# The second group's bias added on VectorE, and low parts made on GpSimd

## The diff under test

For group 1 the four bias matmuls go. One bias matmul fills `cond_ps[0]` during group 0's y, ScalarE copies it to SBUF (`bias_all`, in the place of `conv_raw[:, 0]`), and VectorE adds it to each finished bank of cond(1), writing `cond32` in SBUF (in the place of group 1's half of `x1`, whose load now waits until the low parts of cond are made). The high and low parts of cond(1) are then made from `cond32`. GpSimd makes `conv_lo`, the edge weights' low parts and the four chunks of `down_lo`, which VectorE made before. On ScalarE gelu(0, 2) comes ahead of the first two chunks of `down_hi`, and gelu(0, 3) ahead of the other two; on VectorE `bias_group(1)` comes ahead of the first two residuals.

```diff
@@ -130,6 +130,8 @@
         gelu_sb = s32
         main32, h32 = x_sb[:, 0:TG, :], x_sb[:, TG:NT, :]
         z32, edge32 = mask_sb, mask_sb
+
+        cond32, bias_all = x1[:, 1], conv_raw[:, 0, :]
         wq_sb = h32[:, 0, :]
         mix_prod = s32[:, 2:4, :].rearrange("p a (u o k) -> p (a u) o k", o=C, k=KC)
         agg_terms = s32[0:B, 0, 0:C * KC].rearrange("b (o k) -> b o k", k=KC)
@@ -180,7 +182,8 @@
         w2_hi0_ok = sem("w2_hi0_ok")
         mlp_mm, mlp_gelu = sem("mlp_mm"), sem("mlp_gelu")
         soft, att_exp_ok, att_mm, att_rows_ok = sem("soft"), sem("att_exp_ok"), sem("att_mm"), sem("att_rows_ok")
-        agg_step, bias_ok = sem("agg_step"), sem("bias_ok")
+        agg_step, bias_ok, bias_mm = sem("agg_step"), sem("bias_ok"), sem("bias_mm")
+        bias_all_ok, cond_sum = sem("bias_all_ok"), sem("cond_sum")
         ctx_mm, ctx_step, ctx_w_ok = sem("ctx_mm"), sem("ctx_step"), sem("ctx_w_ok")
         keys_mm, keys_ok = sem("keys_mm"), sem("keys_ok")
         mix_step, mix_ok = sem("mix_step"), sem("mix_ok")
@@ -278,6 +281,7 @@
             regroup(0, 2)
             regroup(0, 3)
 
+            sp.wait_ge(cond_lo, 2 * Q)
             load_x1(1)
             sp.wait_ge(cond_mm, 2 * Q)
             sp.dma_start(wq_sb, wq).then_inc(wq_in, 16)
@@ -307,6 +311,14 @@
         @block.gpsimd
         def _(pool):
             nc.gpsimd.memset(ones, 1.0).then_inc(ones_ok, 1)
+            pool.wait_ge(conv_hi_ok, 2)
+            nc.gpsimd.tensor_tensor(conv_lo[:, :], conv_raw[:, 0, :], conv_hi[:, 0, :].bitcast(F32), ALU.subtract).then_inc(conv_lo_ok, 1)
+            for g in range(NG):
+                nc.gpsimd.tensor_tensor(edge_w2[0:2 * ER, g].rearrange("p g s o -> p (g s o)"), conv_raw[0:2 * ER, 1, :],
+                                        conv_hi[0:2 * ER, 1, :].bitcast(F32), ALU.subtract).then_inc(conv_lo_ok, 1)
+            for d in range(Q):
+                pool.wait_ge(down_hi_ok, d + 1)
+                nc.gpsimd.tensor_tensor(down_lo[:, d, :], down_raw[:, d, :], down_hi[:, d, :].bitcast(F32), ALU.subtract).then_inc(down_ok, 1)
 
         @block.scalar
         def _(act):
@@ -326,10 +338,12 @@
                 nc.scalar.copy(s_hi[:, q, :], s32[:, q, :]).then_inc(s_hi_ok, 1)
 
             def hi_of_cond(g, q):
-                act.wait_ge(cond_mm, g * Q + q + 1)
                 if g:
+                    act.wait_ge(cond_sum, q + 1)
                     act.wait_ge(y_mm, Q)
-                nc.scalar.copy(cond_hi_sb[:, q, :], cond_ps[q][:, :]).then_inc(cond_hi, 1)
+                else:
+                    act.wait_ge(cond_mm, q + 1)
+                nc.scalar.copy(cond_hi_sb[:, q, :], cond32[:, q, :] if g else cond_ps[q][:, :]).then_inc(cond_hi, 1)
 
             def gelu(g, n):
                 c = CHUNKS[n]
@@ -428,13 +442,16 @@
             gelu(0, 0)
             gelu(0, 1)
             context_weights(slice(3 * ER, P), ctx_lo)
+            act.wait_ge(bias_mm, 1)
+            act.wait_ge(conv_lo_ok, 1)
+            nc.scalar.copy(bias_all, cond_ps[0][:, :]).then_inc(bias_all_ok, 1)
+            gelu(0, 2)
+            read_edge(0)
             act.wait_ge(down_in, 16)
             hi_of_weight(down_raw, down_hi, down_hi_ok, (0, 1))
-            gelu(0, 2)
-            read_edge(0)
-            hi_of_weight(down_raw, down_hi, down_hi_ok, (2, 3))
             gelu(0, 3)
             read_edge(Q - 1)
+            hi_of_weight(down_raw, down_hi, down_hi_ok, (2, 3))
             for q in range(Q):
                 hi_of_cond(1, q)
             hi_of_edge(0)
@@ -501,7 +518,8 @@
 
             def lo_of_cond(g, q):
                 dve.wait_ge(cond_hi, g * Q + q + 1)
-                nc.vector.tensor_tensor(cond_lo_sb[:, q, :], cond_ps[q][:, :], cond_hi_sb[:, q, :].bitcast(F32), ALU.subtract).then_inc(cond_lo, 1)
+                cond = cond32[:, q, :] if g else cond_ps[q][:, :]
+                nc.vector.tensor_tensor(cond_lo_sb[:, q, :], cond, cond_hi_sb[:, q, :].bitcast(F32), ALU.subtract).then_inc(cond_lo, 1)
 
             def residual(g, n):
                 c = CHUNKS[n]
@@ -651,21 +669,18 @@
             nc.vector.tensor_tensor(ctx_lo[:, :, :], ctx32[:, :, :], ctx_hi[:, :, :].bitcast(F32), ALU.subtract).then_inc(ctx_step, 1)
             dve.wait_ge(s_lo_ok, Q)
             mix_terms(1)
+            bias_group(1)
             residual(0, 0)
             residual(0, 1)
             mix_sums(1)
-            bias_group(1)
             residual(0, 2)
-            dve.wait_ge(conv_hi_ok, 2)
-            nc.vector.tensor_tensor(conv_lo[:, :], conv_raw[:, 0, :], conv_hi[:, 0, :].bitcast(F32), ALU.subtract).then_inc(conv_lo_ok, 1)
-            for g in range(NG):
-                nc.vector.tensor_tensor(edge_w2[0:2 * ER, g].rearrange("p g s o -> p (g s o)"), conv_raw[0:2 * ER, 1, :],
-                                        conv_hi[0:2 * ER, 1, :].bitcast(F32), ALU.subtract).then_inc(conv_lo_ok, 1)
             residual(0, 3)
-            lo_of_weight(down_raw, down_hi, down_lo, down_hi_ok, down_ok, (0, 1))
+            dve.wait_ge(bias_all_ok, 1)
+            for q in range(Q):
+                dve.wait_ge(cond_mm, Q + q + 1)
+                nc.vector.tensor_tensor(cond32[:, q, :], cond_ps[q][:, :], bias_all, ALU.add).then_inc(cond_sum, 1)
             for q in range(Q):
                 lo_of_cond(1, q)
-            lo_of_weight(down_raw, down_hi, down_lo, down_hi_ok, down_ok, (2, 3))
             second_edge(0)
             lo_of_edge(0)
             lo_of_main(0)
@@ -737,19 +752,28 @@
 
             def cond(g):
 
-                pe.wait_ge(bias_ok, g + 1)
+                if g == 0:
+                    pe.wait_ge(bias_ok, 1)
+                    for q in range(Q):
+                        pe.matmul(cond_ps[q][:, :], ones_r[:, :], bias_rhs[:, g, :], start=True, stop=False)
+                else:
+                    pe.wait_ge(bias_all_ok, 1)
+                pe.wait_ge(mix_ok, g + 1)
+                pe.wait_ge(x_in[g], 16 * TG)
                 for q in range(Q):
                     if g:
                         pe.wait_ge(cond_lo, q + 1)
-                    pe.matmul(cond_ps[q][:, :], ones_r[:, :], bias_rhs[:, g, :], start=True, stop=False)
-                pe.wait_ge(mix_ok, g + 1)
-                pe.wait_ge(x_in[g], 16 * TG)
-                for q in range(Q):
                     for u in range(TG):
                         t = g * TG + u
                         dst = cond_ps[q][:, :].rearrange("p (o b) -> p o b", b=BG)[:, :, u * BT:(u + 1) * BT]
-                        mm = pe.matmul(dst, x_sb[:, t, q * P:(q + 1) * P], mix[:, t], start=False, stop=u == TG - 1)
+                        mm = pe.matmul(dst, x_sb[:, t, q * P:(q + 1) * P], mix[:, t], start=g > 0, stop=g > 0 or u == TG - 1)
                     mm.then_inc(cond_mm, 1)
+
+            def bias_rows():
+
+                pe.wait_ge(bias_ok, 2)
+                pe.wait_ge(cond_lo, 1)
+                pe.matmul(cond_ps[0][:, :], ones_r[:, :], bias_rhs[:, 1, :], start=True, stop=True).then_inc(bias_mm, 1)
 
             def y_terms(c, q, lhs, rhs, first=False, last=False):
                 return pe.matmul(y_ps[c][:, :], lhs[:, q, c * P:(c + 1) * P], rhs[:, q, :], start=first, stop=last)
@@ -919,6 +943,8 @@
                         pe.wait_ge(s_lo_ok, q + 1)
                     y_terms(c, q, s_lo, cond_hi_sb)
             for n, c in enumerate(CHUNKS):
+                if n == 3:
+                    bias_rows()
                 for q in range(Q):
                     if n == 0:
                         pe.wait_ge(cond_lo, q + 1)
```

## The program it belongs to

```python
def reference(x, emb, ...):
    # x: 32 x 32 x 512; emb: 32 x 128
    h = gelu(emb @ W0 + b0); h = gelu(h @ W1 + b1)
    att = softmax(h @ W2 + b2)                       # 32 x 8
    agg_w = einsum('bk,koi->boi', att, weight)
    agg_b = att @ bias_k                             # 32 x 32
    cond = einsum('boi,bih->boh', agg_w, x) + agg_b[:, :, None]
    s = einsum('ds,td->st', w1, w2) * sparse_mask    # 512 x 512
    x = x + gelu(cond @ s + b2)
    # grouped convolution, 9 taps, 4 groups, plus a context term and a bias
    z = conv(x) + einsum('nd,od->no', emb, c_weight)[:, :, None] + bias
    # a base matmul plus a routed low-rank term over 8 experts
    coeffs = softmax(mean(z) @ Wq.T @ keys.T / sqrt(128))
    h = einsum('bsi,eir->bser', z, lora_down)
    return x + z @ W_org.T + einsum('be,bser,ero->bso', coeffs, h, lora_up)
```

## Baseline

| | before |
|---|---|
| time, median of 3 runs | 130.34 us (130.32 to 131.2) |
| the profiled execution | 131.45 us, span 129.6 us |
| granted TensorE clock | 1.00 |
| TensorE busy | 126.1 us (97%) |
| VectorE busy | 91.0 us (70%) |
| ScalarE busy | 52.0 us (40%) |
| GpSimd busy | 0.4 us |
| chain of waits, TensorE's share | 97% |

### Profiler output for the unedited kernel

The page is one execution under the profiler, slowest core; times in us unless marked ns, Lnnn a source line. Parts: engine busy times, 40 slices in busy tenths (PEclk is TensorE's granted clock), DMA queues, the critical chain, the costliest instruction groups (busy, mean ns, idle before and its releaser), DMA issues.

```text
span 129.6 us, 1649 instructions
## 1 busy us (share of the span) xinstructions
PE 126.1 (97%) x620; PEld 105.4 (81%) x620; DVE 91.0 (70%) x150; ACT 52.0 (40%) x89; POOL 0.4 (0%) x5
## 2 busy tenths in 40 slices
PE   6999999999999999999999999999999999999992
PEld 6877889888898878888788887888887888898891
DVE  4547999988999969999799994699901853002231
ACT  4159507999757573682505750250001430000000
POOL 1000000000000000000000000000000000000000
PEclk9999999999999999999999999999999999999999
DMA  4999999933899892052997000000260000000232
GB/s 133 298 392 348 402 349 404 416 154 79 215 240 277 280 366 85 0 126 63 251 207 162 0 0 0 0 0 0 95 233 0 0 0 0 0 0 5 92 143 89
DMA packets 14423, 19.14 MB, mean 148 GB/s; under 512 B 9136, under 2 KB 9808, under 8 KB 13520
## 3 DMA queue, kind: packets, MB, share of 16 engines
q1 hardware_dynamic: 14320, 18.53, 45.1%
q10 hardware_dynamic: 96, 0.51, 1.4%
HBM read 14.84 MB, written 4.19 MB: 147 GB/s over the span
## 4 chain that ended last, share of the span: by engine, by line
PE 97%; DVE 0%; POOLq 0%; issue 0%
PE bank L736 14%; PE bank L735 14%; PE bank L734 14%; PE bank L730 10%; PE bank L755 8%; PE bank L816 6%; PE bank L817 6%; PE bank L822 6%; PE bank L751 6%; PE bank L727 3%; PE bank L800 2%; PE bank L792 2%; PE bank L797 1%; PE bank L796 1%; PE bank L803 1%; PE bank L744 1%
## 5 line engine op out<-in xcount | busy, mean ns | idle before, releaser
L589 DVE TENSOR_TENSOR x<-bank,x 128x512 f32<-128x512 f32 x7 | 4.6, 686 | 14.9 <-PE bank L736 14.9
L735 PE MATMUL bank<-s_hi,cond_lo_sb 128*128 128x512 f32 (+1 forms) x36 | 13.2, 366 | 0.0
L734 PE MATMUL bank<-s_hi,cond_hi_sb 128*128 128x512 f32 (+1 forms) x36 | 13.2, 366 | 0.0
L735 PE MATMUL bank<-z_hi_sb,ffn_lo 128*128 128x512 f32 (+1 forms) x36 | 13.2, 365 | 0.0
L736 PE MATMUL bank<-z_lo_sb,ffn_hi 128*128 128x512 f32 (+1 forms) x36 | 13.2, 365 | 0.0
L736 PE MATMUL bank<-s_lo,cond_hi_sb 128*128 128x512 f32 (+1 forms) x36 | 13.2, 365 | 0.0
L734 PE MATMUL bank<-z_hi_sb,ffn_hi 128*128 128x512 f32 (+1 forms) x36 | 13.2, 365 | 0.0
L816 PE MATMUL bank<-z_hi_sb,down_hi 128*128 128x512 f32 x32 | 12.8, 400 | 0.0
L817 PE MATMUL bank<-z_hi_sb,down_lo 128*128 128x512 f32 x32 | 12.5, 390 | 0.0
L543 DVE STREAM_TRANSPOSE mask_sb<-bank 128x512 f32<-128x512 f32 x8 | 7.9, 1067 | 3.6 <-PE bank L803 3.6
L375 ACT CAST z_hi_sb<-mask_sb 128x512 fp32r<-128x512 f32 x8 | 5.0, 620 | 11.6 <-DVE mask_sb L543 11.6
(11 more groups left out here) (125 smaller groups left out, 248.9 us busy)
## 6 DMA issues: line engine op xcount, KB each, us to landing
x_sb<-in_x SPq DMA_DIRECT2D x8, 256.0 KB, 7.2
x<-in_x_t SPq DMA_DIRECT2D x2, 1024.0 KB, 7.9
spilled<-x SPq DMA_DIRECT2D x8, 256.0 KB, 3.2
x_sb<-spilled SPq DMA_DIRECT2D x8, 256.0 KB, 4.6
out<-x SPq DMA_DIRECT2D x7, 256.0 KB, 2.5
w_raw<-in_attn_w SPq DMA_DIRECT2D x4, 256.0 KB, 4.9
w_raw<-in_attn_w2t SPq DMA_DIRECT2D x4, 256.0 KB, 5.1
mask_sb<-in_mask SPq DMA_DIRECT2D x2, 512.0 KB, 7.0
```

The costliest lines, as they stand in the source:

```text
L734: pe.matmul(dst, lhs_hi, rhs_hi, start=first, stop=False)
L735: pe.matmul(dst, lhs_lo, rhs_hi, start=False, stop=False)
```

## Timing with the edit

Slower: a run takes 1.7% more time than it did.

| | before | after |
|---|---|---|
| time, median | 130.39 us (130.32 to 131.2) | 132.97 us (132.15 to 133.2) |
| ratio to before | | 1.0172, 95% interval 1.0111 to 1.0233 |
| span of the profiled execution | 129.6 us | 131.0 us |
| TensorE, share of the chain of waits | 97% | 69% |
| GpSimd busy | 0.4 us | 10.2 us |

The kernel became slower by 1.1 to 2.3%, and its time lies outside the range that was given. A ratio is formed from single runs and not from the medians (here 132.97 / 130.39 = 1.020), and it leaves out four runs in a slower state: two with ScalarE's order put back, one with the late start of GpSimd, and one of the kernel before.

The account below looks back on a forecast made before the run. TensorE was taken to bound the kernel throughout (97% of the span). From 130.34 us, 0.69 saved on bias matmuls, 0.35 added for a returning wait and 0.2 for collisions gave 130.2 us, range 129.4 to 131.4.

Parts of the forecast that it names:

- Three bias matmuls of 0.23 us saved, 0.69 us in all, with 0.3 to 0.4 us given back at cond's last high part: TensorE, group 2's bias matmuls: one of four stays, saving 0.69 us; a wait of 0.3 to 0.4 us returns.
- GpSimd's work costs nothing if it is only slow: GpSimd's low parts: slowness alone is free, as the convolution wants them near 43.9 us, the down weights at 54.2.
- 0.2 us for collisions of GpSimd with VectorE: GpSimd operations holding up VectorE's, delaying the second group's high and low parts: 0.2 us counted in the likeliest case.
- The way to slower that the prediction named: Collisions delay VectorE by two GpSimd operations of some 1 us ahead of cond's parts: 132.0 us; slower by over 1%: 0.14.
- The new low parts of cond as the operations that collide: VectorE's low parts of cond, read from SBUF and no longer PSUM, were where contention with GpSimd would bear.
- Additions that follow cond's matmuls bank by bank: VectorE, between cond and its high part: 0.62 us apiece, last matmul's result at 38.2 us, addition ending near 38.9.
- VectorE as a whole is no busier: VectorE's total load: three operations of 0.68 to 0.64 us and four low parts leave, four additions come.

## Looking back

### Why the prediction was wrong

The main cause: GpSimd's two edge subtractions held up two tiny VectorE operations, the high and low part of the context term, which took 2.20 us in place of 0.40. These stand ahead of mix of group 1 in VectorE's queue, and ScalarE waits for them ahead of its first gelus. So mix, the third gelu and the fourth came 1.8 to 1.9 us late, and the last residual of group 0 came 1.4 us late. From it the delay reached TensorE in two ways: the additions for cond(1) stand behind it on VectorE, so TensorE waited 1.24 us for cond's first high part; and it is spilled and read back for conv(0), where the last 0.40 us were lost.

TensorE's time from the load of group 0's third y chunk to the first down matmul (the stretch) shows it: 25.70 us before and 27.44 after. With down_lo's subtractions cut to 8 columns, so that only this collision was left, the stretch was 27.44 us again and the kernel took 1.0153 of before. With all of GpSimd's subtractions cut to 8 columns the stretch was 25.37 us and the kernel took 0.9969 of before.

- **Three bias matmuls of 0.23 us saved, 0.69 us in all, with 0.3 to 0.4 us given back at cond's last high part: right.** With GpSimd's work cut, TensorE had one wait there (0.47 us), and the stretch was 0.33 us shorter than before, so 0.36 us were given back.
- **GpSimd's work costs nothing if it is only slow: right but beside the point.** A 128x512 subtraction took 1.30 us on GpSimd and 0.68 on VectorE, and TensorE never waited for one of GpSimd's subtractions. The Trainium skill, "GPSIMD Engine Reference", section "3.1 Elementwise — side-by-side cycle accounting", gives 1.96 times VectorE's time for an addition of two tensors of 2048 fp32 columns; 1.30 / 0.68 = 1.9 for the 512 columns here is close to it.
- **0.2 us for collisions of GpSimd with VectorE: the step that failed.** This term decided the sum, and it measured about 2.1 us (27.44 - 25.37). The way to slower that the prediction named, 132.0 us by two blocked operations of about 1 us ahead of cond's parts, had the mechanism, though not the place; 132.97 us was measured. It shared a chance of 0.14 with anything else that makes the kernel slower by over 1%.
- **The new low parts of cond as the operations that collide: wrong.** One of the four did collide (1.78 us for 0.68), and it cost nothing beside the earlier delay. The operations that counted stand where GpSimd becomes free to run: it starts when ScalarE has made conv_hi, at 25.08 us, and VectorE came to the context operations at 26.73. The prediction names neither; the context operations are short, and the change does not touch them.
- **Additions that follow cond's matmuls bank by bank: only as long as VectorE's queue is free.** In the changed kernel they started at 37.60 us, behind the late residual, when cond's matmuls were nearly over (38.01).
- **"VectorE as a whole is no busier": nearly true, and misleading.** Its busy time was 92.1 us against 91.0. What counts is that its operations became longer where its queue was on the path.

What blocks what is seen in the durations of these traces. Under a GpSimd subtraction, VectorE's operations with two inputs in SBUF were held up: mix and bias_rhs took 1.73 and 1.74 us in place of 0.69 and 0.68, and three of cond's low parts about 1.8 us in place of 0.68. So was the SBUF to SBUF cast of 64 columns, 0.95 us in place of 0.18. Additions with one input in PSUM were not (2.48 and 2.54 us for four). The Trainium skill, "SBUF — State Buffer", section "Who interferes with whom", says that a VectorE operation with two SBUF inputs contends with a GpSimd operation that reads SBUF, that one in a mode with two ports, which a cast can enter, contends with GpSimd too, that the second to issue is blocked for the whole of the first, and that one with a single SBUF input outside those modes is spared. The numbers here agree; whether the cast ran in such a mode is not in the trace. So the price of a collision follows from GpSimd's operation and not from VectorE's: 0.18 us of work took 0.77 us longer, and 0.22 us of work 1.03.

That the added hop through VectorE, the new order of ScalarE or the later load of x1 was to blame is ruled out: all three stayed in the kernel that took 0.9969 of before. And with ScalarE's order alone put back the stretch was 27.71 us, no shorter.

What stays open: whether an order exists in which this work on GpSimd gains. Holding it until mix was made freed the context operations, and the loss came back on cond's low parts (5.79 us for the four, ratio 1.013). With down_lo's subtractions cut as well, the stretch was 25.41 us and the ratio 1.0027 (0.9998 to 1.0055), so the 0.3 us gained in the stretch do not appear in the time. No run has all of down_lo at a time when VectorE reads no two SBUF operands. Also open is why spill and read back took 7.9 us in place of 6.8.

### What to carry to other kernels

Before work is moved to GpSimd, list VectorE's operations in the time in which it will run, short ones first: those with two SBUF inputs, and SBUF to SBUF casts like that of the context term, were held up here until GpSimd's operation ended, however short they were themselves (0.95 us for 0.18). Then follow the queue behind the operation held up to whatever waits on it. Moving cond from PSUM to SBUF turned four operations that had been safe (2.47 us) into such ones (5.79 us under down_lo), which is a price of its own. And a part of a change may be worse alone than in the whole: GpSimd's part alone took 1.037 of before, since its operations start when their inputs are ready: there ScalarE made down_hi earlier, and down_lo fell on mix, bias_rhs and two residuals.

### What the runs showed that was not expected

- One stall cost twice. With GpSimd's part alone TensorE's weight loads idled 3.35 us; the granted clock was then 0.50, its lower level of 1.2 GHz, from about 36 us to 39 us, and cond(1) took 5.80 us in place of 4.62. In the changed kernel the longest idle time there was 1.24 us, and with ScalarE's order put back 2.24 us, and in both the clock stayed at 1.00. This is the profiled run; of the four runs with GpSimd's part alone, one had a mean clock of 1.00 and still took 136.30 us, which is not explained.
- GpSimd's operations were stretched in return: with its start held until mix was made, the two edge subtractions took 3.41 us instead of 2.54, over residual additions, and these took 1.11 and 0.90 us instead of 0.69. With 8 columns a GpSimd subtraction took 0.20 us, and no VectorE operation in its neighbourhood was visibly longer.
